# Pool's indirect transfers paced in fours by the blocks of the experts' outputs

## The edit

Each scatter and gather beside the experts, of groups 1 to 4 and 0 to 3, is cut into fours (two tiles, two choices). Ahead of four number i Pool waits until `y_made` has reached the table's number plus i, that is, until one block more of the experts' outputs has been copied. Scatter 0 and gather 4 stay unpaced. Order, number and size of the transfers are unchanged.

```diff
+PACE_S = {1: -1, 2: 18, 3: 31, 4: 47}
+PACE_G = {0: 12, 1: 39, 2: 52, 3: 72}
...
+            def pace(first, four):
+
+                if first + four > 0:
+                    pool.wait_ge(y_made, first + four)
+
             def scatter(g):
...
                 for t in range(GS[g]):
+                    if g in PACE_S and t % 2 == 0:
+                        pace(PACE_S[g], t // 2)
                     for k in range(2):
...
             def gather(g):
...
                 for t in range(GS[g]):
+                    if g in PACE_G and t % 2 == 0:
+                        pace(PACE_G[g], t // 2)
                     for k in range(2):
```

## The program it belongs to

```python
x = x + _L0_gnn_ref(_layernorm(x), adj, W_rel, b_rel, W_root, ln_gamma, ln_beta)
x = x + _L0_ffn_ref(_layernorm(x), Wg, bg, W1, b1, W2, b2)

def _L0_ffn_ref(x, Wg, bg, W1, b1, W2, b2):        # H = 512, E = 8, K = 2
    gate_scores = jnp.einsum('bsd,ed->bse', x, Wg) + bg
    topk_scores, topk_idx = jax.lax.top_k(gate_scores, K)
    topk_probs = jax.nn.softmax(topk_scores, axis=-1)
    combine = jnp.sum(topk_probs[..., None] * jax.nn.one_hot(topk_idx, E, dtype=x.dtype), axis=-2)
    out = jnp.zeros_like(x)
    for e in range(E):
        h = jax.nn.relu(jnp.einsum('bsd,hd->bsh', x, W1[e]) + b1[e])
        y = jnp.einsum('bsh,dh->bsd', h, W2[e]) + b2[e]
        out = out + combine[..., e:e + 1] * y
    return out
```

## The kernel as it stood

| what | value |
|---|---|
| time, median of 3 runs | 727.6 us (725.41 to 728.7) |
| the profiled execution | 729.02 us, span 727.1 us |
| busy: PE, DVE, ACT, POOL | 406.2, 297.1, 241.2, 248.5 us |
| granted TensorE clock, mean | 0.749 |
| chain that ended last | PE 39%, issue 27%, another core or an unknown queue 14%, DVE 11% |

### One profiled run, no edit

One profiled execution on the slowest core, in us unless ns is written; L12 is line 12 of the kernel. 1 busy time (PEld: TensorE's weight loads), 2 busy tenths in 40 slices (PEclk: granted clock), 3 DMA queues, 4 the chain that ended last, 5 costly groups with the idle time before them and its releaser, 6 DMA issues.

```text
span 727.1 us, 12160 instructions
## 1 busy us (share of the span) xinstructions
PE 406.2 (56%) x3927; PEld 336.9 (46%) x3927; DVE 297.1 (41%) x1023; ACT 241.2 (33%) x519; POOL 248.5 (34%) x263
## 2 busy tenths in 40 slices
PE   4883832499389613997411139955513999216900
PEld 4753631388278502975200029844402987205700
DVE  6884940348147601669200015641302743005651
ACT  3964510378056212664100016612101553003300
POOL 2035067200700573001777720052672000770053
PEclk9985675599669955998755559986755999756965
DMA  9906321131312221142111113231321443211231
GB/s 301 380 26 218 65 69 51 36 89 49 77 48 53 71 67 40 45 74 58 56 51 53 51 51 84 71 82 51 80 68 36 122 107 78 65 55 37 70 130 54
DMA packets 86539, 59.47 MB, mean 82 GB/s; under 512 B 57426, under 2 KB 78546, under 8 KB 85844
## 3 DMA queue, kind: packets, MB, share of 16 engines
q1 hardware_dynamic: 78292, 41.92, 21.1%
q0 software_dynamic: 8192, 16.79, 7.7%
HBM read 19.61 MB, written 28.38 MB: 66 GB/s over the span
## 4 chain that ended last, share of the span: by engine, by line
PE 39%; issue 27%; another core or an unknown queue 14%; DVE 11%; ACT 5%; POOL 2%; DMA 2%; DVEq 0%; SPq 0%; POOLq 0%; ACTq 0%
PE PH L1024 6%; PE PY L1048 6%; PE PY L1053 5%; PE PY L1049 5%; PE PH L1026 5%; PE PH L1025 4%; PE PY L1040 2%; POOL YG L355 2%; PE PB L941 2%; ACT N L775 2%; DVE HL L599 1%; ACT X L768 1%; PE PA L935 1%; PE PA L949 1%
## 5 line engine op out<-in xcount | busy, mean ns | idle before, releaser
L342 POOL DMA_INDIRECT rows<-XHL,IDX x128 | 123.0, 961 | 262.2 <-DVE IDX L571 224.6
L599 DVE SCALAR_TENSOR_TENSOR HL<-PH,HH 128x512 f16<-128x512 f32 (+1 forms) x168 | 108.2, 672 | 240.5 <-ACT HH L832 122.3
L355 POOL DMA_INDIRECT YG<-yrows,IDX x128 | 121.1, 946 | 204.8 <-DMA yrows<-YB 151.4
L832 ACT ACTIVATE HH<-PH 128x512 f16<-128x512 f32 (+1 forms) x168 | 95.4, 581 | 211.2 <-remote 145.8
L1049 PE MATMUL PY<-W2H,HL 128*128 x652 | 125.1, 235 | 25.0 <-issue 25.0
L1048 PE MATMUL PY<-W2H,HH 128*128 x652 | 124.9, 235 | 23.8 <-issue 23.8
L1024 PE MATMUL PH<-XT,W1H 128*128 128x256 f16 (+1 forms) x396 | 107.0, 272 | 48.9 <-issue 47.4
L1053 PE MATMUL PY<-W2L,HH 128*128 x652 | 108.8, 234 | 33.7 <-issue 33.7
L1025 PE MATMUL PH<-XT,W1H 128*128 128x256 f16 (+1 forms) x396 | 106.0, 269 | 36.1 <-issue 36.1
L1026 PE MATMUL PH<-XT,W1L 128*128 128x256 f16 (+1 forms) x396 | 105.8, 269 | 26.4 <-issue 26.4
L840 ACT ACTIVATE YB<-PY 128x256 f32<-128x256 f32 x84 | 31.7, 377 | 203.2 <-remote 126.0
(11 more groups left out here) (192 smaller groups left out, 506.7 us busy)
## 6 DMA issues: line engine op xcount, KB each, us to landing
yrows<-YB SPq DMA_DIRECT2D x37, 256.0 KB
rows<-XT SPq DMA_DIRECT2D x2, 2496.0 KB, 12.6
YG<-in_w SPq DMA_DIRECT2D x2, 2048.0 KB, 11.9
out<-X SPq DMA_DIRECT2D x16, 256.0 KB
X<-in_x SPq DMA_DIRECT2D x3, 1024.0 KB, 5.1
ADJ<-in_adj SPq DMA_DIRECT2D x32, 64.0 KB
rows<-XHL,IDX POOLq DMA_INDIRECT x128
YG<-yrows,IDX POOLq DMA_INDIRECT x128
```

Of the source, the lines that this page charges most:

```text
L342: nc.gpsimd.indirect_dma_start(rows[g % 2], bass.IndirectOffsetOnAxis(ap=IDX[:, col:col + 1], axis=0), XHL[:, src:src + 2 * P].bitcast(F32 ...
L355: nc.gpsimd.indirect_dma_start(YG[g % 2][:, dst:dst + P], None, yrows[g], bass.IndirectOffsetOnAxis(ap=IDX[:, col:col + 1], axis=0)).then_ ...
L599: nc.vector.scalar_tensor_tensor(layer(HL[:, at:at + 2 * BW], p), layer(PH[p % 2 * 2 + h][:, :], p), 0.0, layer(HH[:, at:at + 2 * BW], p), ...
L832: nc.scalar.activation(layer(HH[:, at:at + 2 * BW], p), layer(PH[p % 2 * 2 + h][:, :], p), ACT.Relu).then_inc((hia_made, hib_made)[h], 1)
```

## Measured

The edit saved 13.0% of the run time.

The changed kernel takes 633.36 us (631.21 to 634.48) against 728.15 us for the kernel before; the ratio is 0.870, with a 95% interval of 0.868 to 0.872. That is 94.8 us less. The profiled execution took 633.78 us, its span is 631.9 us, and the mean granted clock is 0.812 where it was 0.749.

A forecast was written before the change was run, and what follows sets the result against it. The prediction took Pool's long runs of indirect transfers, not arithmetic or memory, to bound the kernel. Saving 2 us on each of 56 fours takes 112 us off the path, giving 620 us, range 555 to 695.

The forecast's parts named there:

- a long run of Pool's transfers, and not arithmetic or memory, bounds the experts: Beside the experts, 224 transfers cost 279 us, lost nearly whole, as the kernel stands still while Pool issues them.
- the start of a run is free: At the start of a run of Pool's transfers TensorE executes 58 and 55 matmuls in 5 us, then one in five.
- a block between fours gives the start back: Between fours beside the experts, a block of about 4 us undisturbed lets TensorE's store be filled again.
- 2 us for each of 56 fours, 112 us: Beside the experts, each four of transfers loses 3 us in place of 5, which takes 112 us off the path.
- fours that join: A four (4.99 us) outlasts a block (about 4 us), so fours often join and TensorE still stops, often at half clock.
- TensorE is short of instructions while the transfers hold the DMA path: Reason assumed for TensorE's gaps called "issue" during Pool's long runs: 24 matmuls in 60 us, against 465 in 39 us.
- something in store that is filled again: TensorE lives on its store at the start of Pool's runs; a block between fours lets it be filled again.

## Review

### Why the prediction was right, and where its reason was wrong

The main cause of the 95 us is that Pool's long runs of indirect transfers were broken up. Beside such a run TensorE works freely for five to ten us, some 35 to 60 matmuls, and then nearly stands, whatever the length of the run: 24 matmuls in 60 us within a run of 64 transfers, but 32 to 57 in the five us of a four that stands alone. Beside the experts the kernel before had 7 such runs; the changed one has 34, with pauses between them, and each run more gave back 3.5 us. That it is the breaks, and not the blocks at which the table lets the transfers go, is shown by two kernels. With only the first wait of each scatter and gather, so the same starts but whole runs, the time was 722.5 us. With no table at all, and 1.8 us of clearing by Pool itself between the fours, it was 559.5 us.

Step by step:

- The prediction held that a long run of Pool's transfers, and not arithmetic or memory, bounds the experts. This was right: with all transfers and all arithmetic kept, pauses alone took off 169 us.
- It held that the start of a run is free and that a block between fours gives the start back. Right, and the runs add the length that matters: pauses of 0.19, 0.83 and 1.69 us between the fours, 52 times, gave back 1, 68 and 169 us. The pauses that the table's waits leave have a median of 1.6 us; with pauses of 5.6 us, between runs of eight, each run more gave back 4.0 us, little more than these.
- It priced the gain at 2 us for each of 56 fours, 112 us, and named fours that join as the reason why TensorE would still stop. Measured were 94.8 us, or 1.7 us for each four. The term was sized by fours; at pauses of 1.6 us and more the gain goes by runs, and only 34 came about. Nine of the 22 joins had not been foreseen: in three scatters the first four waits had been met before the addresses were ready, and 20 transfers followed each other. The other 13 are of the kind that was named, a wait met while fours ahead of it went out. No row stood behind the 2 us, so that the sum came so near is in part luck.
- The step that failed is the reason given for the standstill, that TensorE is short of instructions while the transfers hold the DMA path: the transfers do not hold that path. With rows of a quarter of the bytes the traffic in a run fell from 52 to 13 GB/s, and the time was 729.1 us, as before. And in the kernel before, TensorE went on crawling after Pool's last transfer of the long run (issued at 421.83 us), when all DMA engines were idle:

```profile
421.83 0.94 POOL L355 DMA_INDIRECT YG<-yrows,IDX  x1 [0.30 <-issue]
...
424.00:432.00 8.00, 1.24 (x4) 0.42 (x4) 1.47 (x5) 0.60 (x1) 0.00 (x0) 0.50 0.00 0
```

The first line is Pool's timeline. The second is a window of 8 us, whose last three columns are the granted clock, the DMA engines' busy share and GB/s: no transfer of Pool's, no traffic, and 4 matmuls. The last three of these and the next ones in TensorE's timeline, with their idle time before them:

```profile
427.67 0.37 PE L1024 MATMUL PH<-XT,W1H 128*128 128x256 f16 x1 [3.12 <-issue]
430.47 0.37 PE L1025 MATMUL PH<-XT,W1H 128*128 128x256 f16 x1 [2.43 <-issue]
431.87 0.37 PE L1026 MATMUL PH<-XT,W1L 128*128 128x256 f16 x1 [1.03 <-issue]
432.57 0.37 PE L1024 MATMUL PH<-XT,W1H 128*128 128x256 f16 x1 [0.33 <-issue]
432.74 0.42 PE L1025 MATMUL PH<-XT,W1H 128*128 128x256 f16 x1
```

At 432.6 us it is over at once. Nor do the packets of instructions show a path that is held. The DMA queues of the kernel before in 348 to 351 us, six us into the long run (packets, MB, share of 16 engines):

```profile
q0 software_dynamic: 89, 0.17, 18.7%
q8 instruction: 1, 0.02, 2.4%
```

One instruction packet passed between Pool's packets, in 2.4% of 16 engines for 3 us, or 1.15 us; in 440 to 476 us, with Pool silent, four took 0.8% of 36 us, 1.15 us each. How long it had waited before is not shown. From 351 us until the crawl was over at 432.6 us no such packet moved at all: TensorE crawled, and came out of it, with what had been brought. The Trainium skill, on the page "DMA: Bandwidth & Descriptors", section "Queues, rings and completion order", states that each DMA engine goes round its queues packet by packet; by that rule an instruction packet is not held for the length of a run, and the trace agrees.

TensorE gets such a free start without a pause of Pool's too. From 616.1 to 654.9 us the kernel before issues 32 transfers without a pause; TensorE stands for 11 us, until just after ScalarE's copy of a block at 630.6 us, then executes 22 matmuls in 3 us and crawls again (columns: PE, PEld, DVE, ACT, POOL busy and how many; granted clock, DMA share, GB/s):

```profile
620.00:631.00 11.00, 0.15 (x2) 0.00 (x0) 0.00 (x0) 0.38 (x1) 8.38 (x9) 0.70 0.18 54
631.00:634.00 3.00, 2.63 (x22) 2.48 (x23) 0.00 (x0) 0.00 (x0) 2.27 (x3) 0.50 0.47 131
634.00:655.00 21.00, 2.98 (x9) 0.82 (x8) 0.69 (x1) 0.60 (x1) 15.82 (x18) 0.58 0.19 54
```

So the gain, its cause (the breaks) and its size are shown, and the picture of something in store that is filled again fits the runs, though a pause of Pool's is not the only way to fill it. What is in store, and what slows TensorE when it is used up, stays open: not the bytes, not a busy Pool, not the traffic of the moment. That TensorE is short of instructions is not refuted by this, only the DMA path as the reason. No run changed the number of transfers or of their rows, so which of the two counts is not shown either.

### What to carry to other kernels

Where the slices show the compute engines near nothing while Pool issues one indirect transfer behind another (here 128 rows each, one every 1.26 us), don't look for the transfers' bytes first: break the run. Four transfers and a pause of 1.6 to 1.7 us cost Pool a third more time and kept TensorE at work; the pause may be a wait on progress or a clear of a scratch tile, but a wait that is already met makes no pause, so read in Pool's timeline how many runs there really are.

### What was not expected of the hardware

- The crawl outlasts its cause, by more the longer the run: counted from the start of the last transfer, TensorE came back 4 us behind runs of 16 transfers, 6 to 7 us behind runs of 32, and 11 us behind the run of 64.
- In it instructions come at a step: matmuls of the kernel before begin at 365.29, 366.00, 367.40 and 370.21 us, 0.71, 1.40 and 2.81 us apart, and weight loads at 366.69, 368.79 and 370.92 us between them: nearly all steps are multiples of 0.70 us. Outside of the crawl, at the full clock, matmuls begin 0.05 to 0.11 us apart. In the crawl TensorE's granted clock reads 0.50, the lower of its two levels, but half the clock is far from explaining a factor of 20 or more.
- The time did not react to rows of a quarter of the bytes (729.1 us), nor to pauses of 0.19 us (728.6 us), but pauses of 0.83 us took off 68 us.
